# A transformer layer on eight cores: attention's causal-mask multiply and reciprocal copy change engines

**Profile.** The page is one execution under the profiler, slowest core; times in us unless marked ns, Lnnn a source line. Parts: engine busy times, 40 slices in busy tenths (PEclk is TensorE's granted clock), DMA queues, the critical chain, the costliest instruction groups (busy, mean ns, idle before and its releaser), DMA issues.

```text
span 3683.5 us, 33785 instructions; the slowest of 8 cores (3616.7 to 3683.5 us)
## 1 busy us (share of the span) xinstructions
PE 2674.3 (73%) x12416; PEld 1207.5 (33%) x12416; DVE 728.1 (20%) x1139; ACT 611.0 (17%) x764; POOL 590.0 (16%) x381
## 2 busy tenths in 40 slices
PE   1185859595958686875359999999992338886875
PEld 1151515151514242422224444444440003332332
DVE  2312121212121111211221011122227860001001
ACT  3312122222222222220220000000000330000000
POOL 0004040312121212131001111111110001221110
PEclk9997979797979797987669999999996559997987
DMA  4410111202020202099547887887880039999996
GB/s 144 107 20 10 26 21 15 34 1 35 1 35 1 35 1 35 1 92 163 111 42 74 80 77 74 80 77 74 80 77 3 0 30 129 126 124 157 120 108 121
DMA packets 652941, 233.48 MB, mean 63 GB/s; under 512 B 595312, under 2 KB 644464, under 8 KB 646640
## 3 DMA queue, kind: packets, MB, share of 16 engines
q0 software_dynamic: 643088, 176.70, 50.7%
q1 hardware_dynamic: 9696, 54.62, 4.3%
HBM read 391.21 MB, written 16.78 MB: 111 GB/s over the span
## 4 chain that ended last, share of the span: by engine, by line
PE 56%; DMA 18%; DVE 12%; POOL 8%; issue 3%; ACT 3%; DVEq 0%; SPq 0%; POOLq 0%; ACTq 0%
PE pfd L720 12%; PE pfd L713 12%; DMA arena<-w2t 9%; POOL arena L480 7%; PE pfd L344 6%; PE pfd L395 6%; PE pfd L825 6%; DMA arena<-wk 3%; PE pfd L371 3%; DVE arena L509 3%; DVE arena L678 3%; DVE arena L683 3%; DMA arena<-x 3%; PE pfd L569 2%; PE pfd L513 2%
## 5 line engine op out<-in xcount | busy, mean ns | idle before, releaser
L713 PE MATMUL pfd<-arena 128*128 128x512 bf16 x2048 | 777.5, 380 | 11.1 <-DMA arena<-w1t 11.1
L720 PE MATMUL pfd<-arena 128*128 128x512 bf16 x2048 | 777.4, 380 | 2.3 <-DMA arena<-w3t 2.3
L825 PE MATMUL pfd<-arena 128*128 128x512 bf16 x2048 | 477.6, 396 | 90.4 <-DMA arena<-w2t 88.8
L480 POOL TENSOR_TENSOR arena<-arena 128x1024 bf16<-128x1024 bf16 x128 | 271.3, 2119 | 1020.1 <-ACT arena L464 1003.8
L344 PE MATMUL pfd<-arena 128*128 128x512 bf16 x1024 | 237.1, 396 | 144.1 <-DMA arena<-wk 144.1
L825 PEld LDWEIGHTS pfd<-arena 128*128 128x128 bf16 x2048 | 205.1, 101 | 362.4 <-issue 146.2
L713 PEld LDWEIGHTS pfd<-arena 128*128 128x128 bf16 x2048 | 200.6, 98 | 253.4 <-issue 12.4
L720 PEld LDWEIGHTS pfd<-arena 128*128 128x128 bf16 x2048 | 200.6, 98 | 245.1 <-issue 4.2
L464 ACT ACTIVATE arena<-pfd 128x1024 bf16<-128x1024 f32 x192 | 196.4, 1023 | 347.1 <-PE pfd L454 341.4
L431 PE MATMUL pfd<-arena 128*1 128x512 bf16 x448 | 176.5, 394 | 94.5 <-POOL arena L480 93.6
L737 DVE TENSOR_TENSOR arena<-arena,pfd 128x512 bf16<-128x512 bf16 x128 | 88.0, 688 | 737.9 <-ACT arena L729 737.9
(11 more groups left out here) (58 smaller groups left out, 1747.0 us busy)
## 6 DMA issues: line engine op xcount, KB each, us to landing
arena<-w2t POOLq DMA_DIRECT2D x64, 1024.0 KB, 25.1
arena<-w1t POOLq DMA_DIRECT2D x64, 512.0 KB, 8.2
arena<-w3t POOLq DMA_DIRECT2D x64, 512.0 KB, 10.1
arena<-x SPq DMA_DIRECT2D x24, 1024.0 KB, 5.7
arena<-wo POOLq DMA_DIRECT2D x32, 512.0 KB, 11.1
arena<-wq POOLq DMA_DIRECT2D x8, 1024.0 KB, 10.7
arena<-wk POOLq DMA_DIRECT2D x8, 1024.0 KB, 14.8
arena<-wv POOLq DMA_DIRECT2D x8, 1024.0 KB, 18.9
```

What stands on the lines that cost most here:

```text
L480: lambda e, _c=c, _s=slot: e.tensor_tensor(out=pt[:, _s * 1024:(_s + 1) * 1024], in0=pt[:, _s * 1024:(_s + 1) * 1024], in1=mask3[:, _c, :] ...
L713: lambda e, _b=gate_b, _dc=dc, _qb=qb, _buf=buf: e.matmul(pf(_b)[:, :], w1_sv[_buf][:, _dc * 128:(_dc + 1) * 128], xln2T3[:, _dc, _qb * 51 ...
L720: lambda e, _b=lin_b, _dc=dc, _qb=qb, _buf=buf: e.matmul(pf(_b)[:, :], w3_sv[_buf][:, _dc * 128:(_dc + 1) * 128], xln2T3[:, _dc, _qb * 512 ...
L825: lambda e, _b=bank, _hb=hb, _buf=hbuf, _s=slot, _qb=qb: e.matmul(pf(_b)[:, :], colh[_buf][:, (_hb % 32) * 128:((_hb % 32) + 1) * 128], hs ...
```

**Old kernel.**

- measured times, two runs: 3682.62 and 3908.16 us (median 3795.39)
- the profiled execution's time: 3685.07 us
- span of its slowest core (core 6): 3683.5 us
- spans of the eight cores: 3616.7 to 3683.5 us
- TensorE busy with matmuls: 2674.3 us, 73%
- VectorE, ScalarE, GpSimd busy: 728.1, 611.0, 590.0 us
- mean granted TensorE clock, core 6: 0.871 of full speed
- share of the chain that ended last, line 480: 7%

**Computes.**

```python
logits = jnp.einsum('bthd,bThd->bhtT', q, k) * jax.lax.rsqrt(jnp.float32(HEAD_SIZE))
logits = logits - 10000000000.0 * (1.0 - mask)          # causal
weights = jax.nn.softmax(logits, axis=-1)
attn = jnp.einsum('bhtT,bThd->bthd', weights, v).reshape(B_, T_, NUM_HEADS * HEAD_SIZE)
x = x + attn @ w_o + b_o
...
hidden = fwht(jax.nn.silu(ln(x) @ W1.T) * (ln(x) @ W3.T))
x = x + hidden @ W2.T
```

**Modification.** The mask multiply of chunks 8 to 15 goes from GpSimd to VectorE, and the copy of the broadcast reciprocal goes from ScalarE (an Identity activation) to VectorE (a tensor copy). The semaphores follow: the multiply counts on VectorE's semaphore, and the final multiply of the tail no longer waits for ScalarE.

```diff
                     if mask_j == [0, 1]:
-                        V_mk = emit("gpsimd",
+                        V_mk = emit("vector",
                                     lambda e, _c=c, _s=slot: e.tensor_tensor(
                                         out=pt[:, _s * 1024:(_s + 1) * 1024],
                                         in0=pt[:, _s * 1024:(_s + 1) * 1024],
                                         in1=mask3[:, _c, :], op=ALU.mult),
-                                    waits=wmk + [("G", cnt["G"])], inc="G")
+                                    waits=wmk, inc="V")
                         for j in J:
-                            ready[(c, j)] = ("G", V_mk)
+                            ready[(c, j)] = ("V", V_mk)
...
-                    V_cp = emit("scalar",
-                                lambda e, _j=j: e.activation(
-                                    out=rb_sb[:, :], in_=PF[2][:, _j * 512:(_j + 1) * 512],
-                                    func=AF.Identity),
-                                waits=[("T", T_bc)] + g_wait("rb_sb"), inc="S")
-                    g_set(f"pbank{4 + j}", "S", V_cp)
+                    V_cp = emit("vector",
+                                lambda e, _j=j: e.tensor_copy(
+                                    rb_sb[:, :], PF[2][:, _j * 512:(_j + 1) * 512]),
+                                waits=[("T", T_bc)] + g_wait("rb_sb"), inc="V")
+                    g_set(f"pbank{4 + j}", "V", V_cp)
...
-                                waits=[("T", T_av_last[j]), ("S", V_cp)], inc="V")
+                                waits=[("T", T_av_last[j])], inc="V")
```

**Predicted.** GpSimd's masks were taken to bound the second half of each head, with TensorE the limit after the move. Removing the wait gave 90 us, the other terms nothing: 3685 - 90 = 3595 us, 8 in 10 between 3555 and 3630.

**Outcome.** Faster: a run takes 3.0% less time than it did.

The changed kernel took 3578.57 us in the median of 11 runs (3556.12 to 3799.02); the kernel before took 3738.23 us in the median of 10, the two known times among them. The ratio is 0.9697, with a 95% interval of 0.9653 to 0.9741. Both medians include runs in which the cores of a die (cores 0 to 3 or 4 to 7) were granted a lower clock; the ratio leaves these runs out, so it does not equal the ratio of the medians, and a profile that shows such a die is compared on the cores of the other. On the profiled 3685.07 us of before the ratio makes 3573 us, 112 us less (95 to 128). The profiled execution after spans 3570.2 us, on core 2 (before: 3683.5 us, on core 6).

A forecast was written before the change was run, and what follows sets the result against it.

The forecast's parts named there:

- The masks are the limit, and VectorE is fast enough: Chunks 8 to 15 of each head: GpSimd's 2.12 us masks set the pace; on VectorE about 692 ns, with nothing queueing.
- TensorE becomes the limit, at about 1.70 us a chunk: Chunks 8 to 15 after the move: mask and exponential (1,023 ns) both stay below TensorE's 13.59 / 8 = 1.70 us.
- The copy of the reciprocal counts as nothing: Broadcast copy, 32 times: 0.1 us longer on VectorE, 3 us in all, given back by one hand-over less; counted as nothing.
- The denser stretch might fall to half clock: Chunks 8 to 15 at half clock: up to 3.4 us a chunk, kernel up to 3805 us; slower by over 2%: 0.03.
- The size, 90 us: Whole kernel: gain from line 431's 93.6 us wait for masks, less a fraction of a microsecond a head for refilling.
- The prediction's other figure, 98 us: Chunks 8 to 15: at most 19.70 - 13.59 = 6.1 us of wait a head, times 16.
- an earlier issue from the freed GpSimd queue: Output projection: GpSimd, freed of masks, may issue its first loads earlier; no row for it, counted as nothing.

**Why the prediction was right.**

The main cause: in the second half of every head (key chunks 8 to 15) GpSimd needed 2.12 us for the causal mask of one chunk and started one each 2.26 us, while TensorE needs 1.69 us for the chunk's six matmuls, so the mask set the pace of that half. On VectorE the mask takes 0.692 us, and TensorE sets the pace. TensorE's wait for GpSimd's masks was 93.6 us in the profile before, and its wait for the masks is 0.4 us after; attention became 101.8 us shorter in the mean of the eight cores, and the kernel 3.03% faster (ratio 0.9697, 0.9653 to 0.9741).

- *The masks are the limit, and VectorE is fast enough.* Right. With the masks alone moved, and the copy left on ScalarE, the ratio was 0.9666 (0.9595 to 0.9738), as with the whole change. The prediction took the mask's length on VectorE from the butterfly add of the same shape, 692 ns; the mask measured 692 ns.
- *TensorE becomes the limit, at about 1.70 us a chunk.* Right: the masks of the changed kernel start 1.69 us apart, and with the masks of these chunks left out altogether TensorE's pitch was still 1.69 us and attention only 4.8 us shorter. That the estimate came within 0.01 us is partly luck: it divided the busy time of one stretch before, 13.59 us, by eight chunks, and that stretch held 46 matmuls, where eight chunks have 48, but also the longer ends in front of its pauses; the two lie opposite ways.
- *It is the length and not the engine.* This the prediction took for granted. With half of each of these masks given back to GpSimd, 1.41 us of work a chunk, the masks started 1.69 us apart as well, and TensorE waited 18.1 us for GpSimd in place of 93.6. In this kernel a long operation on a slow engine costs nothing in the row of chunks as long as it is shorter than the pace of the limiting engine; what stays visible is a part of the first one's length and of the last one's, 0.81 and 0.36 us in one head.
- *The copy of the reciprocal counts as nothing.* Right: it takes 692 ns on VectorE and 597 on ScalarE, and the saved hand-over between the engines gives the difference back. From the start of the matmul that spreads the reciprocal to the start of the final multiply it is 3.01 us before (1016.46 to 1019.47) and after (963.03 to 966.04), and the tail of a head measured 13.38 us before and 13.31 after. With the copy alone moved, attention took 1409.2 us in the mean of cores 4 to 7, in place of 1408.2.
- *The denser stretch might fall to half clock.* This was the prediction's strongest way to a slower kernel, and it did not come about: over a head's chunks the granted clock is 1.00 (2.4 GHz) before and after, with TensorE busy 23.12 of 30.25 us and then 22.41 of 23.53. Only the next head, right behind a tail in which TensorE was idle most of the time, starts at a mix of 1.2 and 2.4 GHz, 0.83 over its first 11.6 us before and 0.82 after.
- *The size, 90 us.* Too low; this is the term that was mis-sized, and attention gave 101.8 us, 6.36 us a head. The prediction took the 93.6 us that the row-sum matmul waits for GpSimd's masks, 5.85 us a head, and subtracted a little for refilling the pipeline. There was next to nothing to subtract: 0.4 us of waiting for masks is left. And a part of the gain lies in TensorE's own busy time, which fell by 0.71 us over one head's chunks, 23.12 to 22.41 us for the same matmuls, 0.16 us of it a matmul whose record is missing after. In front of a pause the last matmuls count as busy to their end (0.59 us for the two logits matmuls of a chunk); where TensorE runs on, the next matmul starts 0.53 us after them. The 93.2 us of waiting and 16 times 0.55 us, an estimate from that one head, come to 102 us. The prediction's other figure, 98 us from TensorE's idle share in one head, came nearer.
- *The rest.* The mean span of the cores fell by 114.4 us, 12.6 us more than attention. Nearly all of it, 12.4 us, lies between the start of the down projection and the end, which took 617.1 us in the mean with the change, 626.7 us with the masks alone moved, and 629.5 us before. It differs by 9.6 us between two kernels with the same masks, so it is not shown to be an effect of the change; nothing in the prediction stood for it. TensorE's wait for output-projection weights, where an earlier issue from the freed GpSimd queue might show, went from 15.1 to 12.5 us in the mean of the cores, too little to tell.

**What to carry to other kernels.**

Compare, stage by stage, the length of each engine's work per step with that of the limiting engine; the operation that never waits for its input there (here eight GpSimd masks one behind the other in 17.95 us) sets the pace, though the engine was only 16% busy over the kernel. The gain of moving it ends at the next engine's pitch, so read that pitch first, from a place where nothing holds it up; anything shorter than it is free in the row of steps, wherever it runs, and shows only at the start and the end of a series. A row of waiting (93.6 us here, of 101.8) gives the size of the gain a little low, because a pause also shows in the busy time of the matmuls in front of it.

**What was not expected of the hardware.**

A bf16 multiply of two 128x1024 tiles took 2119 ns on GpSimd and 692 ns on VectorE, a ratio of 3.1. The Trainium skill (GPSIMD Engine Reference, 3.1 Elementwise) states a ratio of 1.96 for a float32 add of two inputs, 2048 elements long; the trace's ratio for bf16 is larger, and it is the one that counts here.

In the kernel whose masks were cut in two, a GpSimd and a VectorE multiply of the halves of one chunk run side by side, and the one that starts second is held up. Two pairs of core 6, whose starts lie 0.03 us apart; first one in which GpSimd started ahead, then one in which VectorE did (count, then shortest, median and longest in ns, first and last start in us):

```profile
L482 POOL TENSOR_TENSOR arena<-arena x1: 1147/1147/1147, 281.8 to 281.8; 128x512 bf16<-128x512 bf16 x1
L482 DVE TENSOR_TENSOR arena<-arena x1: 1399/1399/1399, 281.8 to 281.8; 128x512 bf16<-128x512 bf16 x1
...
L482 DVE TENSOR_TENSOR arena<-arena x1: 425/425/425, 956.2 to 956.2; 128x512 bf16<-128x512 bf16 x1
L482 POOL TENSOR_TENSOR arena<-arena x1: 1405/1405/1405, 956.3 to 956.3; 128x512 bf16<-128x512 bf16 x1
```

GpSimd takes 1.15 us when it is first and 1.41 us when it is second; VectorE takes 0.42 us when it is first and 1.40 us when it is second. The Trainium skill (SBUF — State Buffer, Who interferes with whom) states that a VectorE instruction with two SBUF inputs contends with a GpSimd instruction that reads SBUF, that contention is an exclusive lock, and that issue order decides who is blocked. The trace agrees, but for a small overlap: the second one ends a little earlier than if it had started only at the first one's end, VectorE 0.28 us after it and not 0.42, GpSimd 1.01 us after it and not 1.15.
